# Attention stage: seven tiles by a float32r table on TensorE instead of five by bf16, one-hot rows on VectorE instead of ScalarE

**Profile.** The page is one execution under the profiler, slowest core; times in us unless marked ns, Lnnn a source line. Parts: engine busy times, 40 slices in busy tenths (PEclk is TensorE's granted clock), DMA queues, the critical chain, the costliest instruction groups (busy, mean ns, idle before and its releaser), DMA issues.

```text
span 10226.3 us, 80982 instructions
## 1 busy us (share of the span) xinstructions
PE 6469.2 (63%) x21671; PEld 3367.5 (33%) x21671; DVE 5013.5 (49%) x8628; ACT 3261.4 (32%) x4929; POOL 5757.4 (56%) x6031
## 2 busy tenths in 40 slices
PE   5666666666666666666516666666666666666662
PEld 3333333433333333434312222222222222222221
DVE  6676666667666666777633222222222222222222
ACT  2323232323323232222203333333333333333330
POOL 6666666666666666666565445555445554445555
PEclk7777777777777777777657777777777777777775
DMA  2111111111111111111101111111111111111111
GB/s 51 37 34 37 35 37 35 37 37 35 37 35 37 35 37 33 29 31 31 40 14 35 29 28 30 31 30 30 30 27 30 31 30 30 29 28 30 30 30 23
DMA packets 338423, 331.33 MB, mean 32 GB/s; under 512 B 184277, under 2 KB 279541, under 8 KB 337859
## 3 DMA queue, kind: packets, MB, share of 16 engines
q0 software_dynamic: 196032, 148.74, 11.5%
q1 hardware_dynamic: 142370, 182.39, 5.7%
HBM read 219.80 MB, written 110.86 MB: 32 GB/s over the span
## 4 chain that ended last, share of the span: by engine, by line
PE 37%; issue 29%; another core or an unknown queue 18%; ACT 7%; DVE 6%; DMA 1%; SPq 1%; ACTq 0%; POOL 0%; DVEq 0%; POOLq 0%
PE tpw L545 25%; PE hid L545 6%; ACT early L570 2%; PE hid L490 2%; ACT hid L564 2%; PE hid L494 2%; PE tpw L501 2%; DVE msgs L882 1%; DVE prod L817 1%; DVE red L829 1%; DVE early L829 1%; ACT hv L577 1%; ACT junk_row L593 1%; ACT early L581 1%
## 5 line engine op out<-in xcount | busy, mean ns | idle before, releaser
L402 POOL DMA_INDIRECT early<-in_x_wide,idx x3126 | 2991.1, 957 | 1919.2 <-DVE prod L817 988.5
L402 POOL DMA_INDIRECT prod<-table,idx x2500 | 2374.1, 950 | 2305.4 <-PE hid L545 1568.4
L545 PE MATMUL tpw<-xs,early 128*128 128x462 bf16 x7000 | 2221.3, 393 | 1048.5 <-issue 1038.5
L501 PE MATMUL tpw<-w3s,early 128*128 128x256 f32 x6252 | 2039.0, 492 | 54.5 <-DVE prod L817 53.8
L501 PEld LDWEIGHTS tpw<-w3s,early 128*128 128x128 f32 x6252 | 1521.3, 252 | 761.9 <-issue 353.9
L545 PE MATMUL tpw<-big,early 128*128 128x462 bf16 x3500 | 1383.6, 395 | 586.6 <-issue 585.9
L494 PE MATMUL hid<-hid,w2s 128*128 128x384 f32 x1044 | 633.2, 699 | 1742.4 <-ACT hid L564 1108.6
L1079 DVE TENSOR_TENSOR prod<-tpw,mask 128x462 f32<-128x462 f32 x500 | 319.8, 640 | 2729.9 <-remote 2185.4
L570 ACT ACTIVATE early<-hid,b2s 64x384 f32<-64x384 f32 x1044 | 602.3, 577 | 2905.0 <-remote 1857.9
L545 PEld LDWEIGHTS tpw<-xs,early 128*128 128x128 bf16 x7000 | 702.3, 101 | 2031.0 <-issue 1454.4
L808 DVE TENSOR_TENSOR prod<-tpw,early 128x1152 f32<-128x1152 f32 x521 | 704.7, 1353 | 886.0 <-remote 813.7
(11 more groups left out here) (176 smaller groups left out, 5718.0 us busy)
## 6 DMA issues: line engine op xcount, KB each, us to landing
scan<-prod SPq DMA_DIRECT2D x125, 425.0 KB
early<-in_x_wide,idx POOLq DMA_INDIRECT x3126
scan<-sums SPq DMA_DIRECT2D x130, 384.0 KB
early<-qrows SPq DMA_DIRECT2D x126, 320.0 KB
prod<-table,idx POOLq DMA_INDIRECT x2500
early<-in_radial_t SPq DMA_DIRECT2D x262, 48.0 KB
big<-in_sh SPq DMA_DIRECT2D x131, 48.0 KB
idx<-in_src SPq DMA_DIRECT2D x262, 6.0 KB
```

Of the source, the lines that this page charges most:

```text
L402: return pool.indirect_dma_start(out=dest, out_offset=None, in_=source, in_offset=bass.IndirectOffsetOnAxis(ap=index, axis=0))
L501: mm = pe.matmul(tpw_v(b)[:, t, :], hid2[:, b, at:at + P], w3s[:, :], start=True, stop=True)
L545: mm = pe.matmul(found[i][:, 0:BC], hot[k][:, g, i * P:(i + 1) * P], split(s, g), start=g == 0 and s == 0, stop=g == NBATCH - 1 and s == S ...
```

**Old kernel.**

| what | value |
|---|---|
| median of three runs | 7700.68 us (7698.39 to 7708.93) |
| profiled execution, its span (no time of its own is recorded) | 10226.3 us |
| mean granted TensorE clock, profiled execution | 0.737 |
| TensorE busy, profiled | 6469.2 us, 63% of the span |
| VectorE | 5013.5 us, 49% |
| ScalarE | 3261.4 us, 32% |
| POOL | 5757.4 us, 56% |
| VectorE, 7000 to 8000 us (26 blocks) | 283.43 us |
| VectorE's reduction that ends a tile's pick (L1087) | 624 ns |
| ScalarE's Square and Relu for a group (L688, L696) | 827 and 814 ns |
| gathers of the first stage | 3126, 957 ns each |
| gathers of the attention stage | 2500, 950 ns each |

**Task.**

```python
# layer 1, per edge: network on 8 radial features -> 256 weights -> tensor product with h[src]
x = layernorm(x + self(x) + segment_sum(messages, dst) / 4)
# layer 2
s_src = h @ attn_w[:d]; s_dst = h @ attn_w[d:]
e = s_src[src] + s_dst[dst]
e = where(e >= 0, e, 0.01 * e)
m = segment_max(e, dst); ex = exp(e - m[dst])
out = segment_sum(h[src] * (ex / segment_sum(ex, dst)[dst])[:, None], dst)
x = layernorm(h + out)
```

**Change tried.** Seven tiles of a block are found by TensorE and 18 are gathered by POOL. The table is split into two float32r parts instead of three bf16 parts, so a tile takes 14 matmuls, and a block 98 instead of 105. The one-hot rows are made by VectorE, one comparison for each of 7 groups and each of two chunks (4 and 3 tiles), into one buffer instead of two; the matmuls of a chunk wait for its comparisons, and the comparisons wait for the matmuls of the block before to have read the chunk. The seven tiles use five PSUM banks in turn. Buffers of the second stage are laid over buffers of the first, and the set-up of the sources' rows moves into another buffer.

```diff
+F32R = mybir.dt.float32r
-PT = 5
+PT = 7
 GT1 = BT - PT
-SPLITS = 3
+CHUNKS = ((0, (PT + 1) // 2), ((PT + 1) // 2, PT))
+SPLITS = 2
+BANKS = 5
...
+            lows = sb2("lows", [P, NJ * TW], F32R)
+            highs = sb2("highs", [P, NJ * TW], F32R)
+            hot_f = sb2("hot", [P, NBATCH * PC], F32R)
+            qb = [sb2(f"qb{i}", [P, PC]) for i in range(2)]
...
-                pool.wait_ge(found_ready, b * PT + 2 * PT)
+                pool.wait_ge(found_ready, b * PT + PT)
...
-            def find_rows(b, k):
-                pe.wait_ge(hot_ready, b * NBATCH + NBATCH + 2)
-                for i in range(PT):
-                    pe.wait_ge(found_used, b * PT + i + 1)
-                    for g in range(NBATCH):
-                        for s in range(SPLITS):
-                            mm = pe.matmul(found[i][:, 0:BC], hot[k][:, g, i * P:(i + 1) * P], split(s, g),
-                                           start=g == 0 and s == 0, stop=g == NBATCH - 1 and s == SPLITS - 1)
-                    mm.then_inc(found_ready, 1)
+            def find_rows(b):
+                for c, (first_tile, end_tile) in enumerate(CHUNKS):
+                    pe.wait_ge(hot_ready[c], b + 1)
+                    for i in range(first_tile, end_tile):
+                        before = BANKS if i >= BANKS else PT if i >= PT - BANKS else PT - BANKS
+                        pe.wait_ge(found_used, b * PT + i + 1 - before + PT)
+                        at = (i - first_tile) * P
+                        for g in range(NBATCH):
+                            for s in range(SPLITS):
+                                mm = pe.matmul(found[i % BANKS][:, 0:BC], hot(c)[:, g, at:at + P], split(s, g),
+                                               start=g == 0 and s == 0, stop=g == NBATCH - 1 and s == SPLITS - 1)
+                        mm.then_inc(found_ready, 1)
...
-                    act.activation(near[g % 2], qb[k], ACT.Square, bias=near_bias[:, g:g + 1])\
-                       .then_inc(near_ready, 1)
...
-                    act.activation(hot[k][:, g, :], near[g % 2], ACT.Relu, scale=-2.0, bias=one)\
-                       .then_inc(hot_ready, 1)
...
-                hi, mid, lo = (split(s, b).rearrange("p (w j) -> p w j", j=BJ) for s in range(SPLITS))
-                rest = picked[0]
+                hi, lo = (split(s, b).rearrange("p (w j) -> p w j", j=BJ) for s in range(SPLITS))
                 link(dve.tensor_copy(hi, whole))
-                link(dve.tensor_tensor(rest, whole, hi, ALU.subtract))
-                link(dve.tensor_copy(mid, rest))
-                dve.tensor_tensor(lo, rest, mid, ALU.subtract).then_inc(splits_ready, 1)
+                dve.tensor_tensor(lo, whole, hi, ALU.subtract).then_inc(splits_ready, 1)
...
+            def one_hot(b, n, k, c):
+                first_tile, end_tile = CHUNKS[c]
+                if c == 0:
+                    dve.wait_ge(qb_in[k], n * 16 + 16)
+                dve.wait_ge(found_ready, b * PT + end_tile)
+                for g in range(NBATCH):
+                    ins = dve.tensor_scalar(hot(c)[:, g, :], qb[k][:, first_tile * P:end_tile * P],
+                                            slot_of[:, g:g + 1], None, ALU.is_equal)
+                ins.then_inc(hot_ready[c], 1)
...
                     dve.wait_ge(found_used, b * PT + PT + i + 1)
                     dve.tensor_reduce(ring[:, k, GT1 + i, :], picked[i % 2], AX, ALU.add).then_inc(picked_ready, 1)
+                    if i + 1 == CHUNKS[0][1]:
+                        one_hot(b + 1, n + k, 1 - k, 0)
+                one_hot(b + 1, n + k, 1 - k, 1)
```

More of the change, by code:

```diff
@@ L49 @@
 SJ = 512 // D
-PT = 5
+PT = 7
+PA = GT * MUL * 3 * MUL
 GT1 = BT - PT
@@ L53 @@
 BC = BJ * TW
-SPLITS = 3
+CHUNKS = ((0, (PT + 1) // 2), ((PT + 1) // 2, PT))
+SPLITS = 2
+BANKS = 5
 ROUND = 12582912.0
-assert NBATCH * BJ == NJ and BC <= 512 and PT <= 5
+assert NBATCH * BJ == NJ and BC <= 512 and BC % 2 == 0 and BANKS <= PT <= 2 * BANKS
 TPAD = (ITERS + 1) * SLOTS * GT
@@ L60 @@
 ABSENT = 1 << 20
+rows_end = 2 * SLOTS * HC + SLOTS * GT * XW
 SHC = 4 * CT
+LATE = (TPAD * 4 - 2 * BLOCKS * PT - 3 * PC) // SHC
 BLOCK_STEPS = 6
@@ L101, in build @@
         attns = sb("attns", [P, 2 * D])
-        bases = sb("bases", [P, 1 + BJ + NBATCH + 1])
+        bases = sb("bases", [P, 1 + BJ + NBATCH])
         iota = bases[:, 1:1 + BJ]
-        near_bias = bases[:, 1 + BJ:1 + BJ + NBATCH]
-        one = bases[:, 1 + BJ + NBATCH:]
+        slot_of = bases[:, 1 + BJ:1 + BJ + NBATCH]
         ident = sb("ident", [P, P])
@@ L113, in build @@
         filled = big[:, 2 * T:3 * T]
-        split_lo = big[:, 3 * T:3 * T + NJ * TW // 2].bitcast(BF16)
         dstf = sb("dstf", [P, T])
         keep = sb("keep", [P, T])
[L117 to L144, removed]
+        msgs_f = sb("msgs", [P, 120 * D])
+        sums_f = sb("sums", [P, 120 * D])
         prod_f = sb("prod", [P, 2 * 2 * PA])
@@ L147, in build @@
         prod_b = [prod_f[:, (2 * i + 1) * PA:(2 * i + 2) * PA] for i in range(2)]
[L148 to L152, removed]
+        idx = sb("idx", [P, SLOTS, GT], I32)
         def msgs(m, tiles):
@@ L158, in build @@
         state = sb("state", [P, D])
-        v_f = sb("v_f", [P, max(3 * BJ * D, 2 * PC)])
+        v_f = sb("v_f", [P, 3 * BJ * D])
         v = [v_f[:, i * BJ * D:(i + 1) * BJ * D].rearrange("p (j d) -> p j d", d=D) for i in range(3)]
         amod = sb("amod", [P, BLOCKS * PT])
[L162 to L168, removed]
+        slots_at = LATE * SHC
+        rounded = big[:, slots_at:slots_at + BLOCKS * PT]
+        src_pe_i = big[:, slots_at + BLOCKS * PT:slots_at + 2 * BLOCKS * PT]
+        rows_at = slots_at + 2 * BLOCKS * PT
+        row_i32, row_q, rounded_row = (big[0:BLOCKS + 2, rows_at + i * PC:rows_at + (i + 1) * PC] for i in range(3))
+        assert rows_at + 3 * PC <= TPAD * 4
         mask = sb("mask", [P, 2, PT, BJ])
         enter = sb("enter", [P, ITERS + 1])
-        firsts = xs_f[:, 0:FIRSTS].bitcast(I32)
-        junk_at = rows_end + 2 * BLOCKS * PT + PC
-        junk = early[:, junk_at:junk_at + FIRSTS // 2].bitcast(BF16)
         nodes_s = sb("nodes_s", [P, SEARCHES + 1])
         firsts_less = sb("firsts_less", [P, SEARCHES + 1])
-        junk_row = sb("junk_row", [P, ROW])
         half_firsts = sb("half_firsts", [P, 1])
         row_i = sb("row_i", [P, 1], I32)
-        dst_row = sb("dst_row", [P, ROW], I32)
         rows_all = [sb(f"rows_all{i}", [P, NJ + 1]) for i in range(2)]
@@ L226, in build, with sb1, sb2, split @@
                   for i in range(2)]
+        with ExitStack() as first:
+            def sb1(name, shape, dt=F32):
+                return first.enter_context(nc.sbuf_tensor(name, shape, dt))
+            xs_f = sb1("xs", [P, max(NJ * TW, FIRSTS)])
+            early = sb1("early", [P, rows_end + NC * MUL * CT + FIRSTS // 2])
+            hid1 = sb1("hid1", [P, HC])
+            hv = sb1("hv", [P, 2, HALF * GT, 3 * MUL])
+            bprod = sb1("bprod", [P, HALF * GT, 3, MUL])
+            red_0 = sb1("red", [P, NC, MUL, CT])
+            tmp = sb1("tmp", [P, 3, MUL, CT])
+            keep8 = sb1("keep8", [P, 2, PIECE * CT])
+            junk_row = sb1("junk_row", [P, ROW])
+            dst_row = sb1("dst_row", [P, ROW], I32)
+        with ExitStack() as second:
+            def sb2(name, shape, dt=F32):
+                return second.enter_context(nc.sbuf_tensor(name, shape, dt))
+            lows = sb2("lows", [P, NJ * TW], F32R)
+            highs = sb2("highs", [P, NJ * TW], F32R)
+            hot_f = sb2("hot", [P, NBATCH * PC], F32R)
+            qb = [sb2(f"qb{i}", [P, PC]) for i in range(2)]
+        xs = xs_f[:, NJ * (TW - D):NJ * TW].rearrange("p (j d) -> p j d", d=D)
+        assert all((b + 1) * BC <= NJ * (TW - D) + (b + 1) * BJ * D for b in range(NBATCH))
+        result = xs_f[:, 0:NJ * D].rearrange("p (j d) -> p j d", d=D)
+        firsts = xs_f[:, 0:FIRSTS].bitcast(I32)
+        rad = early[0:2 * NB, 0:SLOTS * HC].rearrange("p (k c) -> p k c", k=SLOTS)
+        hid2 = early[:, SLOTS * HC:2 * SLOTS * HC].rearrange("p (b c) -> p b c", b=2)
+        rows = early[:, 2 * SLOTS * HC:rows_end].rearrange("p (k t c) -> p k t c", k=SLOTS, t=GT)
+        early_red = early[:, rows_end:rows_end + NC * MUL * CT].rearrange("p (c w t) -> p c w t", c=NC, w=MUL)
+        red = [red_0, early_red]
+        junk = early[:, rows_end + NC * MUL * CT:].bitcast(BF16)
+        def split(s, g):
+            return (highs, lows)[s][:, g * BC:(g + 1) * BC]
+        def hot(c):
+            first_tile, end_tile = CHUNKS[c]
+            return hot_f[:, NBATCH * P * first_tile:NBATCH * P * end_tile].rearrange("p (g e) -> p g e", g=NBATCH)
         hid = pb("hid", [P, 2, 512])
@@ L273, in build @@
         qb_in = [sem(f"qb_in{i}") for i in range(2)]
-        splits_ready, near_ready, hot_ready = sem("splits_ready"), sem("near_ready"), sem("hot_ready")
```

(56 more changed lines are left out.)

**Outcome.** The edit saved 2.6% of the run time.

| | time |
|---|---|
| before | 7700.23 us (7698.39 to 7708.93, 4 runs) |
| changed | 7502.0 us (7498.84 to 7507.15, 4 runs) |
| ratio | 0.9743 (0.9729 to 0.9756): 2.6% or 198 us less |

What follows compares the result with a forecast made beforehand. The prediction took POOL's gathers, 1.25 us each, to bound the kernel: 7,701 - 312 (250 gathers fewer) + 40 (gathers held back by VectorE) is about 7,425 us. It predicted 7,420 us, range 7,370 to 7,600.

Steps and rivals of the forecast that it cites:

- POOL sets the stage: Attention stage: a timed block is 20 x 1.25 = 25 us of gathers; 250 fewer save 312 us.
- TensorE stays under POOL: Attention block: 98 float32r matmuls at one pass take 19.1 us, under POOL's 22.5 us.
- The two-pass case: Float32r matmuls take two passes: 38 us a block, ending near 9,300 us; slower in all had chance 0.12.
- half the clock: Chunk waits keep TensorE's clock at the lower level: 38 us a block, near 9,300 us; slower in all 0.12.
- VectorE stays under POOL: Attention block: picks 8.8 us, softmax 4.6 us and comparisons, together 18 to 21 us, under 22.5 us.
- the 4.2 and the 7.3 us of the forecast: VectorE's 14 comparisons a block: 4.2 us at the rate of an earlier operation, 7.3 us at one element a cycle.
- The comparisons hold gathers back: Attention stage: bursts of VectorE operations delay POOL's gathers, adding 0.3 us a block, 40 us.
- the sum: Whole kernel: 7,701 us less 312 for gathers removed plus 40 for gathers held back, about 7,425 us.

Runs made afterwards that it cites:

- the halves alone: The changed kernel with each VectorE comparison split into two of half the length, 28 a block instead of 14: 7451.12 us, ratio 0.9666.

**Why the forecast was right, and where its sizes were off.**

The forecast was 7,420 us, from 7,370 to 7,600; the changed kernel took 7502.0 us against 7700.23, 198 us less. The main cause is that POOL sets the attention stage and has two gathers fewer a block: 250 gathers of 0.945 + 0.30 us are 311 us. About 88 us of it are given back because VectorE's comparisons hold gathers back, 18 us at the start of the attention stage, and the rest, about 7 us, in the first stage.

**POOL sets the stage: right.** The forecast held this against the first profile, in which POOL waited 13 us a block for TensorE, because 5,900 gathers at 1.25 us fill 7,375 of the 7,701 us. (Its 38.5 us for a block of that profile are 37.5: 534 gathers are 26.7 blocks. Nothing hangs on it.) A second profiled execution of the kernel before, of 7,687.9 us, shows it: a block is 25.0 us, 20 gathers of 1.25 us, and POOL's wait for TensorE is 1.2 us in 1,000. With one more tile gathered in each block, 125 gathers, the kernel before took 154 us more, 1.24 us a gather. And with the change made but five tiles found, as before, it was 37 us slower than before: the gain comes from the number of gathers.

**TensorE stays under POOL: right, with less room than said.** The forecast took 0.195 us for a float32r matmul of 462 columns, 19.1 us a block. They follow each other at 0.21 us, 20.6 us a block, with the clock at the higher level: the granted clock is 0.98 over 5000 to 6000 us. TensorE waits another 1.7 us a block for its banks to be read, so 22.3 of the 23.2 us of a block are taken. The two-pass case, or half the clock, did not come. That seven tiles fit hangs on two parts: with a third matmul for each group (147 a block) the kernel took 8449.75 us. An eighth tile is already too much: 112 x 0.21 = 23.5 us against 17 gathers, and 7559.65 us.

**VectorE stays under POOL: right.** Its comparisons run at 5.2 us a block, between the 4.2 and the 7.3 us of the forecast. It is busy 778 us of 1,000 in the changed kernel, 18.0 us a block where the forecast had 18 to 21, and waits 193 us for gathers to land.

**The comparisons hold gathers back: true, but forecast from a row that does not show it, and mis-sized.** The forecast put 0.3 us a block, 40 us, from one gather in the first stage that started 0.8 us late (51.25 us) while VectorE ran a series of operations of some 600 columns. That gather did not wait for the series. It begins a group of six gathers, and by the kernel's code such a group waits until VectorE's line 817 has run for an earlier group. The timelines of VectorE in the first profile, then of VectorE and POOL in the second, show it:

```profile
49.13 1.35 DVE L817 TENSOR_TENSOR prod<-tpw,hv 128x1152 f32<-128x1152 f32 x1
```

```profile
53.60 1.35 DVE L817 TENSOR_TENSOR prod<-tpw,hv 128x1152 f32<-128x1152 f32 x1
```

```profile
55.75 0.94 POOL L402 DMA_INDIRECT early<-in_x_wide,idx  x1 [1.21 <-DVE prod L817]
```

In both profiles the late gather starts 0.8 us after the end of line 817, though in the second the series had run before, from 43.95 to 49.1 us. The gathers beside the series took 0.94 to 0.96 us, as always. So that there was a loss to add was luck, not a reading.

In the attention stage the loss is real. A gather that runs beside 512-column comparisons takes 1.1 to 1.3 us instead of 0.95, and the mean is 983 ns instead of 945: 0.038 x 18 = 0.7 us a block. With the comparisons left out after the first block, the gathers were at 945 ns and the gain on before was 286 us instead of 198: 88 us (86 us by the length of the stage in the two profiles, 2,840 us against 2,926). On this the Trainium skill, page "SBUF — State Buffer", section "SBUF: two separate sides", says that GpSimd, when it writes the descriptors of its own DMAs, is locked out while VectorE runs an operation that takes the port pair both share, as a float32 copy from SBUF to SBUF does. The trace agrees in that the comparisons, and not VectorE's picks, lengthen the gathers; it shows 0.1 to 0.35 us on a gather, not a stop for the 2.85 us of the whole series. Beside single long operations of VectorE at the start of the attention stage gathers took far longer, the first of these beside a scan of 6.67 us (4421.76 us), the second beside an operation of 3.42 us (4432.74 us):

```profile
4422.90 6.29 POOL L411 DMA_INDIRECT prod<-table,idx  x1 [0.31 <-issue]
...
4433.13 3.85 POOL L411 DMA_INDIRECT prod<-table,idx  x1 [0.30 <-issue]
```

In the kernel before they took 6.26 and 3.84 us, so they are no part of the 88 us. That the shared port is the way by which it happens was not shown: reading and writing every second element, meant to slow the comparisons to one element a cycle, left them at 481 ns and the gathers at 978. Nor does one rule of length fit: comparisons of 512, 384 and 192 columns cost the gathers time and those of 256 almost none.

**What the sum left out.** The first block of gathers is followed by a wait, in the timeline of POOL in the changed kernel:

```profile
4465.50 0.94 POOL L411 DMA_INDIRECT prod<-table,idx  x1 [18.48 <-PE tpw L557]
```

VectorE makes the first one-hot rows now, and they stand behind its other work at the start of the stage. The timelines of VectorE and of TensorE in the changed kernel:

```profile
4432.74 3.42 DVE L1046 TENSOR_TENSOR big<-big,msgs 128x3125 f32<-128x3125 f32 x1
4436.74 2.12 DVE L1049 MEMSET msgs<- 128x2475 f32 x1 [0.58 <-DVE big L1046]
...
4439.21 5.19 DVE L1060 TENSOR_SCALAR hot<-qb,bases 128x512 fp32r<-128x512 f32 x14 [0.23 <-DVE prod L1050]
```

```profile
4442.23 0.75 PE L557 MATMUL tpw<-highs,hot 128*128 128x462 f32 x1 [11.67 <-DVE hot L1060]
```

The comparisons start 25 us after the first gather and TensorE's first matmul 28 us after it. In the kernel before ScalarE had made those rows meanwhile, VectorE could pick the first five tiles one after the other from 4417.8 us on without waiting, and POOL has no wait over 0.5 us there. With the 18 us, the attention stage comes out: 3,131 - 311 + 88 + 18 = 2,926 us, and it lasted 2,926 us in the profile.

The stage also started later, at 4,414 us against 4,392 us in the two profiles, which come from different chips; on one chip it started 7 to 15 us later with seven or eight tiles than with four or five. On one chip this is lost in the first 700 us of the kernel, most of it in one wait of POOL for the indices of the first stage. The timelines of POOL, in the second profile of the kernel before and in the changed kernel:

```profile
39.86 0.94 POOL L402 DMA_INDIRECT early<-in_x_wide,idx  x1 [4.62 <-DMA idx<-in_src]
```

```profile
46.06 0.95 POOL L411 DMA_INDIRECT early<-in_x_wide,idx  x1 [12.09 <-DMA idx<-in_src]
```

The wait is 4.6 us with the change and five tiles, and 14.2 us with eight, so it goes with the number of tiles found. The indices are loaded behind the tables of the found tiles' sources, which grow with it (875 columns a partition instead of 625); that this is what delays them was not tested. The remaining difference between the two profiles, some 10 us, is open and may be one between chips.

**A better version.** The 88 us can be had back almost whole. With the second chunk's one-hot rows on ScalarE and the first chunk's comparisons in operations of 256 columns, the gathers are at 946 ns, and the kernel takes 7411.19 us, 0.9637 (0.9621 to 0.9653) of before. All of it on ScalarE is too much for that engine (7479.98 us), and the halves alone leave 958 ns a gather (7451.12 us).

**What to carry to other kernels.**

Before reading waits from a profile, set its span beside the timed runs: here it was 10,226 us against 7,701 us, and the waits in it were gone in a profile of 7,688 us. Before pricing a late start as contention, look at what that instruction waits for: the 0.8 us that the forecast took for it were a wait for a buffer. The number of gathers times the distance of two starts (busy time plus issue) said what bounds the kernel. When work moves to VectorE in a stage whose bound is POOL's gathers, look at how long a gather takes beside that very kind of operation: the change kept every engine under its limit and still lost 88 of 311 us.

**What the runs showed of the hardware.**

- A float32r matmul of 128 x 128 by 462 columns started every 0.21 us at the full clock, a bf16 one every 0.195 us. A float32 table split into two float32r parts so takes less of TensorE than one split into three bf16 parts: 98 matmuls and 20.6 us for seven tiles, where 147 at the bf16 rate would be 28.7 us by estimate.
- The length of a comparison is not what alone decides how much a gather loses: series of 512, 384 and 192 columns cost 20.3, 8.2 and 8.0 us in 1,000, those of 256 columns 1.1 us.
- A gather can be held up by much more than 0.35 us: 3.85 us beside one VectorE operation of 3.42 us over 3,125 columns, where back-to-back comparisons of 0.48 us cost it 0.1 to 0.35 us.
- Comparisons that step over every second element were as fast as contiguous ones, 481 against 480 ns on average for 512 columns.
